# Every fourth one-hot step of a sorted summing pass made by ScalarE instead of VectorE

## The chip, the cores and the metric

The kernel runs on one core of one Trainium2 chip. The metric is the device time of one execution in microseconds (us). A core has five engines with a queue each: TensorE (PE, its weight loads PEld), VectorE (DVE), ScalarE (ACT), GpSimd (POOL) and SyncE (SP), which here only issues transfers.

## The reference

Four graph layers in a row on 12,500 nodes and 200,000 edges, each with a residual and a layer norm. The change lies in the third layer:

```python
def _L2_gnn_ref(x, edge_index, edge_attr, weight, bias):
    row, col = (edge_index[0], edge_index[1])
    alpha = jnp.concatenate([x[row], x[col]], axis=-1) @ weight
    alpha = edge_attr[:, None] * alpha
    sums = jax.ops.segment_sum(alpha, row, num_segments=num_node)
    counts = jax.ops.segment_sum(jnp.ones((row.shape[0],), dtype=alpha.dtype), row, num_segments=num_node)
    out = sums / jnp.maximum(counts, 1.0)[:, None]
    return out + bias
```

`row` is the source node of an edge, and the edges come sorted by their destination `col`. So the sum over `row` needs the edges in another order than they are in.

## The kernel before

The third layer has three parts. `pass_scatter` writes a row of 68 numbers for each edge (features times weight, weight, a one, and two tags: destination and source) to the DRAM tensor `scattered`, in the order of the source node's bucket, where a bucket is 128 nodes. It also sums the first 232 steps of that order on the side (`EARLY_STEPS`). `pass_sum` then does the other 353 steps (`LATE_STEPS`), and `node_sums` turns the sums into node rows.

A step of `pass_sum` is a pair of a group of 512 edges (4 tiles of 128, `B4`) and a bucket that has edges in it. Each step does this:

```python
dve.wait_ge(landed[b], loads(base))
...
act.load([at], s.pair_tile[0:1, bass.ds(q + EARLY_STEPS, 1)])
...
wait(sp, part_ready, q - ROUND + 1)
wait(sp, kept, q - ROUND + 1)
```

Of the kernel before, what the change touches and what calls it, by code (L numbers as in the profile page):

```python
# [21 lines left out]
ALU = mybir.AluOpType  # L22
ACT = mybir.ActivationFunctionType
AX_X = mybir.AxisListType.X

P = 128
# [9 lines left out]
B4 = 4  # L36
ROUND = 8
# [11 lines left out]
F = C + 2  # L49
SENT = F + 2  # L50
TAG = F
# [11 lines left out]
EARLY_STEPS = EARLY_GROUPS + NT - 1  # L63
LATE_STEPS = GROUPS_E - EARLY_GROUPS + NT - 1
# [50 lines left out]
def rounds(eng, tick, behind, between=None, total=NB):  # L115

    ahead = -(-behind // ROUND) if behind > ROUND else 1
    whole = total // ROUND
    for b in range(ahead * ROUND):
        tick(b // ROUND * ROUND, b % ROUND)  # L120
    if between is not None:
        between()
    with eng.Fori(ahead, whole) as r:
        base = r * ROUND
        for b in range(ROUND):
            tick(base, b)
    for b in range(total - whole * ROUND + behind):
        tick((whole + b // ROUND) * ROUND, b % ROUND)
# [31 lines left out]
def live(base, b, lag, total=NB):  # L160

    return not isinstance(base, int) or 0 <= base + b - lag < total

def wait(eng, sem, value):

    if not isinstance(value, int) or value > 0:
        eng.wait_ge(sem, value)  # L168
# [1585 lines left out]
def pass_sum(nc, s):  # L1754

    wk = Carver(s.work)
    onehot = wk.f32(2 * B4 * P).rearrange("p (r t n) -> p r t n", r=2, t=B4)
    ring = wk.f32(ROUND * B4 * SENT).rearrange("p (r t f) -> p r t f", r=ROUND, t=B4)  # L1760
    sums = s.arena[0:F, 0:NTP * P]
    names = ("onehot_ready", "part_ready", "added", "kept")
    onehot_ready, part_ready, added, kept = (s.sem("sum_" + n) for n in names)
    landed = [s.sem(f"sum_landed{k}") for k in range(ROUND)]
    PART = 0
    places = s.scattered.rearrange("(g p t) f -> p g (t f)", p=P, t=B4)

    def loads(base):

        return base * (16 // ROUND) + 16  # L1770

    biased = s.sem("sum_biased")

    with nc.Block() as block:
        @block.gpsimd
        def _(pool):
            for k in range(4):
                x = s.Xv[:, k * (NTP // 4):(k + 1) * (NTP // 4), 0:C]
                nc.gpsimd.tensor_tensor(x, x, s.bias.unsqueeze(1).broadcast_to((P, NTP // 4, C)), ALU.add).then_inc(biased, 1)
            pool.wait_ge(biased, 4)  # L1780

        @block.sync
        def _(sp):
            at = sp.alloc_register("sum_load_tile")
            group = sp.alloc_register("sum_load_group")

            def tick(base, b):
                q = base + b
                sp.load([at], s.pair_tile[0:1, bass.ds(q + EARLY_STEPS, 1)])
                sp.reg_alu(group, at, 2, ALU.logical_shift_right)  # L1790
                of = sp.snap(group, min_val=0, max_val=GROUPS_E - 1)
                wait(sp, part_ready, q - ROUND + 1)
                wait(sp, kept, q - ROUND + 1)
                sp.dma_start(ring[:, b].rearrange("p t f -> p (t f)"),
                             places[:, bass.ds(of, 1), :].rearrange("p g n -> p (g n)")).then_inc(landed[b], 16)
            rounds(sp, tick, 0, total=LATE_STEPS)
            for k in range(ROUND):
                sp.wait_ge(landed[k], 16 * (-(-(LATE_STEPS - k) // ROUND)))

        @block.tensor  # L1800
        def _(pe):
            def tick(base, b):
                q = base + b
                pe.wait_ge(onehot_ready, q + 1)
                wait(pe, added, q - 1)
                for i in range(B4):
                    m = nc.tensor.matmul(s.bank(PART + b % 2)[0:F, 0:P], ring[:, b, i, 0:F], onehot[:, b % 2, i, :],
                                         start=i == 0, stop=i == B4 - 1)
                m.then_inc(part_ready, 1)
            rounds(pe, tick, 0, total=LATE_STEPS)  # L1810

        @block.scalar
        def _(act):
            at = act.alloc_register("sum_keep_tile")

            def tick(base, b):
                q = base + b
                act.load([at], s.pair_tile[0:1, bass.ds(q + EARLY_STEPS, 1)])
                to = bass.ds(act.snap(at, min_val=0, max_val=(GROUPS_E - 1) * B4), B4)
                act.wait_ge(landed[b], loads(base))  # L1820
                wait(act, kept, q)
                nc.scalar.copy(s.sorted_weight[:, to], ring[:, b, :, C])
                nc.scalar.copy(s.sorted_dst[:, to], ring[:, b, :, TAG])
                nc.scalar.copy(s.sorted_src[:, to], ring[:, b, :, TAG + 1]).then_inc(kept, 1)
            rounds(act, tick, 0, total=LATE_STEPS)

        @block.vector
        def _(dve):
            v = nc.vector
            at = dve.alloc_register("sum_bucket")  # L1830

            def tick(base, b):
                q = base + b
                if live(base, b, 2, LATE_STEPS):
                    dve.load([at], s.pair_bucket[0:1, bass.ds(base + (b - 2 + EARLY_STEPS), 1)])
                    to = sums[:, bass.ds(dve.snap(dve.snap(at, min_val=0, max_val=NT) * P), P)]
                if live(base, b, 0, LATE_STEPS):
                    wait(dve, part_ready, base + (b - 1))
                    dve.wait_ge(landed[b], loads(base))
                    v.scalar_tensor_tensor(out=onehot[:, b % 2], in0=ring[:, b, :, TAG + 1:SENT].broadcast_to((P, B4, P)),  # L1840
                                           scalar=s.pair_first[:, bass.ds(q + EARLY_STEPS, 1)],
                                           in1=s.iota_row[:, :].unsqueeze(1).broadcast_to((P, B4, P)),
                                           op0=ALU.subtract, op1=ALU.is_equal).then_inc(onehot_ready, 1)
                if live(base, b, 2, LATE_STEPS):
                    dve.wait_ge(part_ready, base + (b - 1))
                    wait(dve, added, base + (b - 2))
                    v.tensor_tensor(to, s.bank(PART + b % 2)[0:F, 0:P], to, ALU.add).then_inc(added, 1)
            rounds(dve, tick, 2, total=LATE_STEPS)
            dve.wait_ge(added, LATE_STEPS)
# [296 lines left out]
def phases(nc, s, A, out):  # L2146
    with nc.cleanup_on_exit():
        prepare_gin(nc, s, A)
    with nc.cleanup_on_exit():
        pass_pna(nc, s, A)  # L2150
        node_pna_out(nc, s, A)
        node_pna_gru(nc, s, A)
    with nc.cleanup_on_exit():
        pass_scatter(nc, s, A)
        pass_sum(nc, s)
        node_sums(nc, s, A)
    with nc.cleanup_on_exit():
        pass_gather(nc, s, A, out)
# [88 lines left out]
```

## Time and profile before

| | |
|---|---|
| median of 3 runs | 9291.4 us (9289.82 to 9292.16) |
| the profiled execution, its own time | 9289.83 us |
| its span, first to last instruction | 9288.1 us |
| mean granted TensorE clock | 0.658 of full |
| busy: PE, DVE, POOL, ACT | 68%, 63%, 68%, 21% |
| `pass_sum` in the trace | first transfer issued at 6757.1 us, last add starts at 7188.0 us |

The profile gives for each group of instructions its busy time, the mean of one, and the idle time of its engine just before them with what ended it. An engine can be idle in that sense while its sequencer, marked with a q (SPq, ACTq, DVEq), runs register instructions, loads of numbers and waits. The profile's lines on waits name only a wait that something else ended; time that a sequencer spends on its own instructions is "issue", or is not named.

### The profile page before, as it was taken

How to read it: one execution, taken by the hardware profiler on the slowest of the kernel's cores; microseconds unless marked ns; L12 is line 12 of the kernel's file. 1: busy time of each engine (PE TensorE's matmuls, PEld its weight loads, DVE VectorE, ACT ScalarE, POOL GpSimd, SP SyncE). 2: the span in 40 equal slices, each digit the busy share in tenths (PEclk: the TensorE clock that was granted, in tenths of full speed). 3: DMA queues.
4: the chain of work that ended last, by engine and by line, in shares of the span. 5: the costliest groups of instructions: out<-in, count | busy, mean ns of one | idle time of the engine just before them, and what ended most of it. 6: DMA issues, size and time to landing. Idle time of an engine off the chain costs nothing. (4 is left out here: it accounts for less than half of the span.)

```text
span 9288.1 us, 179564 instructions
## 1 busy us (share of the span) xinstructions
PE 6362.2 (68%) x32196; PEld 5447.7 (59%) x32197; DVE 5867.5 (63%) x18151; ACT 1922.5 (21%) x7270; POOL 6271.8 (68%) x6482
## 2 busy tenths in 40 slices
PE   4544444788999999998644457666678566555567
PEld 3444444666777777777644346666567566544456
DVE  6655555667777777777755767777577644333344
ACT  0000000113444444444211111111123211111111
POOL 7777777746777777772277777777710577777775
PEclk8555555558999999999755555555599555555555
DMA  5111111212222222221112122333234111111121
GB/s 150 27 27 27 27 27 27 54 32 46 53 53 53 53 53 53 53 53 32 37 53 53 50 60 79 79 78 78 72 104 110 32 27 27 27 27 27 27 32 30
DMA packets 592139, 466.64 MB, mean 50 GB/s; under 512 B 270427, under 2 KB 482701, under 8 KB 591789
## 3 DMA queue, kind: packets, MB, share of 16 engines
q0 software_dynamic: 208464, 223.84, 12.4%
q1 hardware_dynamic: 359409, 228.62, 10.4%
q10 hardware_dynamic: 24172, 13.18, 0.5%
q8 instruction: 29, 0.48, 0.0%
q14 instruction: 65, 0.53, 0.0%
HBM read 377.08 MB, written 86.42 MB: 50 GB/s over the span
## 5 line engine op out<-in xcount | busy, mean ns | idle before, releaser
L1596 POOL DMA_INDIRECT scattered<-work x1664 | 1660.7, 998 | 846.7 <-issue 489.3
L1896 POOL DMA_INDIRECT work<-x_saved,work x1564 | 1483.0, 948 | 983.0 <-DMA work<-arena 506.6
L265 POOL DMA_INDIRECT work<-message_table,work x1664 | 1602.6, 963 | 633.2 <-issue 505.9
L571 POOL DMA_INDIRECT work<-in_x_dram,work x1564 | 1497.9, 958 | 487.3 <-issue 474.8
L1940 PE MATMUL psum<-work 128*128 x4680 | 1109.7, 426 | 816.9 <-SPq L1915 722.1
L1940 PEld LDWEIGHTS psum<-work 128*128 128x128 f32 x4680 | 1030.9, 329 | 900.1 <-issue 894.9
L662 PE MATMUL psum<-work 128*128 x3904 | 937.6, 423 | 755.3 <-SPq L469 691.8
L662 PEld LDWEIGHTS psum<-work 128*128 128x128 f32 x3904 | 865.3, 329 | 863.1 <-issue 860.0
L1662 PE MATMUL psum<-X,work 128*128 x3328 | 808.9, 421 | 751.5 <-DVE work L1734 708.1
L2011 DVE TENSOR_SCALAR work<-work,arena 128x128 f32<-128x128 f32 x2340 | 660.0, 358 | 990.3 <-PE psum L1940 810.9
L1662 PEld LDWEIGHTS psum<-X,work 128*128 128x128 f32 x3328 | 732.8, 324 | 877.2 <-issue 874.2
L845 DVE TENSOR_SCALAR work<-iota_row,arena 128x128 f32<-128x128 f32 x1952 | 547.5, 366 | 663.9 <-PE psum L662 629.7
L1148 DVE TENSOR_TENSOR arena<-psum,arena 128x256 f32 x1664 | 686.3, 412 | 250.4 <-issue 246.8
L1061 PE MATMUL psum<-work 128*128 128x256 f32 x3328 | 793.1, 381 | 2.0 <-ACT work L1104 2.0
L1061 PEld LDWEIGHTS psum<-work 128*128 128x128 f32 x3328 | 600.7, 190 | 76.2 <-issue 7.2
L1708 DVE SCALAR_TENSOR_TENSOR psum<-work,psum 128x106 f32<-128x106 bf16 (+2 forms) x1664 | 552.1, 332 | 103.8 <-issue 38.8
L1104 ACT ACTIVATE work<-psum,by_step 128x128 f32<-128x128 f32 x1664 | 474.3, 367 | 479.8 <-PE psum L1069 479.8
L1710 DVE SCALAR_TENSOR_TENSOR psum<-work,psum 128x106 f32<-128x106 bf16 (+2 forms) x1664 | 553.5, 333 | 0.0
L1964 ACT ACTIVATE work<-iota_row,arena 128x128 f32<-128x128 f32 x585 | 233.9, 400 | 1488.3 <-DVE work L2011 1416.4
L1173 DVE TENSOR_TENSOR_SCAN work<-work,psum 128x512 f32<-128x512 bf16 x416 | 527.8, 1269 | 0.1
L1078 PEld LDWEIGHTS psum<-X,work 128*128 128x128 f32 x3328 | 405.2, 192 | 138.9 <-issue 138.9
L1078 PE MATMUL psum<-X,work 128*128 x3328 | 462.3, 282 | 0.0
(336 smaller groups left out, 9505.3 us busy)
## 6 DMA issues: line engine op xcount, KB each, us to landing
work<-reset_rows SPq DMA_DIRECT2D x416, 128.0 KB, 3.2
work<-rel_rows SPq DMA_DIRECT2D x416, 128.0 KB
work<-scattered SPq DMA_DIRECT2D x353, 136.0 KB, 2.1
arena<-scattered SPq DMA_DIRECT2D x232, 136.0 KB
work<-message_table,work POOLq DMA_INDIRECT x1664
scattered<-work POOLq DMA_INDIRECT x1664
work<-in_x_dram,work POOLq DMA_INDIRECT x1564, 2.5
work<-x_saved,work POOLq DMA_INDIRECT x1564
```

Source lines behind the costliest of these rows:

```text
L265: pool.indirect_dma_start(ring_rows(b % RING, i), None, table, bass.IndirectOffsetOnAxis(ap=slots[:, b, i:i + 1], axis=0)).then_inc(landed ...
L571: pool.indirect_dma_start(ring[:, b, i, 0:C], None, A["x"], bass.IndirectOffsetOnAxis(ap=at(i), axis=0)).then_inc(landed[b], 16)
L662: m = nc.tensor.matmul(s.bank(PART + b % 2)[:, 0:C1], onehot[:, b % 2, i, :], ring_flat[:, bass.ds(of + i * C1, C1)], start=i == 0, stop=i ...
L1061: m = nc.tensor.matmul(s.bank(PART + b % 2 * 2, 2)[:, i * W4:(i + 1) * W4], onehot[:, (b - 4) % 4, i, :], parts[:, (b - 4) % 4, i, C:5 * C ...
L1078: m = nc.tensor.matmul(s.bank(MESSAGE)[:, i * C:(i + 1) * C], spread[:, (b - 1) % 2, i, :], s.X[:, bass.ds(tiles[i], C)], start=False, sto ...
L1148: v.tensor_tensor(to, s.bank(PART + b % 2 * 2, 2)[:, i * W4:(i + 1) * W4], to, ALU.add).then_inc(added, 1)
L1596: pool.indirect_dma_start(s.scattered, bass.IndirectOffsetOnAxis(ap=at, axis=0), rows[:, b, i, :], None).then_inc(sent[b], 16)
L1662: m = nc.tensor.matmul(s.bank(X_BANK + b % 2)[:, i * C1:(i + 1) * C1], spread[:, b % 2, i, :], s.X[:, bass.ds(tiles[i], C1)], start=True, ...
L1710: v.scalar_tensor_tensor(out=counter[:, window], in0=bucket_row[:, window], scalar=at, in1=counter[:, window], op0=ALU.is_equal, op1=ALU.a ...
L1896: pool.indirect_dma_start(ring[:, b, i, :], None, table, bass.IndirectOffsetOnAxis(ap=slots[:, b, i:i + 1], axis=0)).then_inc(landed[b], 16)
L1940: m = nc.tensor.matmul(s.bank(PART + b % 2)[:, 0:C], onehot[:, b % 2, i, :], ring_flat[:, bass.ds(of + i * C1, C)], start=i == 0, stop=i = ...
L2011: m = v.tensor_scalar(onehot[:, b % 2, i], numbers[:, b % 4], s.sorted_src[:, at], s.sorted_weight[:, at], ALU.is_equal, ALU.mult)
```

## The change

In each round of eight steps, steps 3 and 7 get their one-hots from ACT. In the 353 steps these are 88. ACT uses three operations: the offset of each edge, `first - source` (four numbers); the square of column number plus offset for each of the four tiles (`Square` with the offset as bias, 128 columns each); and `Relu(1 - 2 * square)` over all 512 columns, which is 1 where the square is 0 and 0 elsewhere. They go into a third place, `by_act`. ACT does this after the landing wait of the step and ahead of the step's three copies. DVE skips the one-hot in these steps, keeps its add, and uses its two places for the other three of four steps. Its waits on `part_ready` follow `BEFORE`.

```diff
-    onehot = wk.f32(2 * B4 * P).rearrange("p (r t n) -> p r t n", r=2, t=B4)
+    onehot, by_act = (wk.f32(n * B4 * P).rearrange("p (r t n) -> p r t n", r=n, t=B4) for n in (2, 1))
+    distance, offset = wk.f32(B4 * P).rearrange("p (t n) -> p t n", t=B4), wk.f32(B4)
...
+    ACT_MAKES = [b % 4 == 3 for b in range(ROUND)]
+    PLACE, BEFORE = (0, 1, 0, None, 1, 0, 1, None), (3, 3, 2, None, 3, 3, 2, None)
+    def steps_done(base, b):
+        return base + b // 4 * 4
...
-                pe.wait_ge(onehot_ready, q + 1)
+                if ACT_MAKES[b]:
+                    pe.wait_ge(act_ready, q + 1)
+                    ones = by_act[:, 0]
+                else:
+                    pe.wait_ge(onehot_ready, q + (2 if b % 4 == 2 else 1))
+                    ones = onehot[:, PLACE[b]]
...
                 act.wait_ge(landed[b], loads(base))
+                if ACT_MAKES[b]:
+                    nc.scalar.activation(offset, ring[:, b, :, TAG + 1], ACT.Identity, bias=s.pair_first[:, bass.ds(q + EARLY_STEPS, 1)],
+                                         scale=-1.0).then_inc(act_steps, 1)
+                    act.wait_ge(act_steps, steps_done(base, b) + 1)
+                    wait(act, part_ready, q - 3)
+                    for i in range(B4):
+                        m = nc.scalar.activation(distance[:, i, :], s.iota_row[:, :], ACT.Square, bias=offset[:, i:i + 1])
+                    m.then_inc(act_steps, 3)
+                    act.wait_ge(act_steps, steps_done(base, b) + 4)
+                    nc.scalar.activation(by_act[:, 0], distance, ACT.Relu, bias=1.0, scale=-2.0).then_inc(act_ready, 4)
                 wait(act, kept, q)
...
-                if live(base, b, 0, LATE_STEPS):
-                    wait(dve, part_ready, base + (b - 1))
+                if live(base, b, 0, LATE_STEPS) and not ACT_MAKES[b]:
+                    wait(dve, part_ready, base + (b - BEFORE[b] + 1))
```

```order
L1818 ISA
L1818 TENSOR_LOAD arena
L168 REGISTER_ALU
L1822 ISA
L1822 COPY arena<-work 128x4
L1823 ISA
L1823 COPY arena<-work 128x4
L1824 ISA
L1824 COPY arena<-work 128x4
```

And in a loop tick whose one-hot ACT makes, after the change:

```order
L1833 TENSOR_LOAD arena
L1838 ISA
L1838 ACTIVATE work<-work,arena 128x4
L1843 ACTIVATE work<-iota_row,work 128x128
L1843 ACTIVATE work<-iota_row,work 128x128 x3
L1845 REGISTER_ALU
L1846 ACTIVATE work<-work 128x512
L168 REGISTER_ALU
L1848 ISA
L1848 COPY arena<-work 128x4
L1849 ISA
L1849 COPY arena<-work 128x4
```

Six ACTIVATE instructions stand between the landing wait and the three copies. The first Square waits for the offset, and Relu waits for the last Square.

DVE's queue from step 2 to step 4 of a loop round after the change:

```order
L1866 SCALAR_TENSOR_TENSOR work<-work,arena,iota_row 128x512
L1873 ISA
L1873 TENSOR_TENSOR arena<-psum,arena 66x128
L1861 ISA
L1861 TENSOR_LOAD arena
...
L1873 ISA
L1873 TENSOR_TENSOR arena<-psum,arena 66x128
L1861 ISA
L1861 TENSOR_LOAD arena
L1866 ISA
L1866 SCALAR_TENSOR_TENSOR work<-work,arena,iota_row 128x512
```

Between the one-hot of step 2 and that of step 4 there are now two adds and no one-hot; SP's and POOL's queues are as they were.

## Rows read from the trace of the kernel before

**Rows 1.** The span, and busy time by engine in the steady part of pass_sum.

```profile
span 9288.1 us, 179564 instructions
...
core 0: us, PE busy (x) PEld busy (x) DVE busy (x) ACT busy (x) POOL busy (x), PEclk, DMA share, GB/s
...
6790.00:7180.00 390.00, 347.10 (x2634) 279.38 (x2634) 312.06 (x658) 130.09 (x978) 0.00 (x0) 1.00 0.42 116
```

**Rows 2.** Who waited for whom in pass_sum: SP's queue, DVE, ACT.

```profile
SPq L1794 <- PE psum L1807: 6.7, 5, 2.9
...
DVE work L1840 <- DMA work<-scattered: 79.1, 101, 49.2
DVE work L1840 <- PE psum L1807: 48.8, 168, 1.3
...
ACT arena L1822 <- DMA work<-scattered: 333.2, 351, 48.4
```

**Rows 3.** SP's queue from 6790 to 7180 us: durations in ns; the merged timeline.

```profile
L1789 SPq TENSOR_LOAD <-arena x326: 266/267/278, 6790.1 to 7179.4; - x163
...
L1794 SPq DMA_DIRECT2D work<-scattered x325: 345/346/354, 6790.8 to 7178.9; - x163
...
DMA to landing us min/median/max: 1.9/2.1/2.4
...
6800.37 378.89 SPq L1794 DMA_DIRECT2D work<-scattered  x317
```

**Rows 4.** Timeline of PE, DVE and SP in the loop.

```profile
6952.34 0.75 DVE L1840 SCALAR_TENSOR_TENSOR work<-work,arena,iota_row 128x512 f32<-128x512 f32 x1 [0.17 <-PE psum L1807]
...
6953.40 0.85 PEld L1807 LDWEIGHTS psum<-work 128*66 128x66 f32 x8 [0.27 <-DVE work L1840]
...
6954.64 0.75 DVE L1840 SCALAR_TENSOR_TENSOR work<-work,arena,iota_row 128x512 f32<-128x512 f32 x1 [0.17 <-PE psum L1807]
```

**Rows 5.** ACT's timeline: ticks 3 and 4 of the start, then a loop's end.

```profile
6762.17 0.20 ACT L1822 COPY arena<-work 128x4 f32 x1 [0.49 <-DMA work<-scattered]
...
6762.38 0.19 ACT L1824 COPY arena<-work 128x4 f32 x1
6762.95 0.20 ACT L1822 COPY arena<-work 128x4 f32 x1 [0.38 <-DMA work<-scattered]
...
6954.77 0.20 ACT L1824 COPY arena<-work 128x4 f32 x1
6955.77 0.20 ACT L1822 COPY arena<-work 128x4 f32 x1 [0.81 <-DMA work<-scattered]
```

**Rows 6.** ACT elsewhere: timeline of four in a row, a wait on itself, two groups.

```profile
7272.76 1.28 ACT L1964 ACTIVATE work<-iota_row,arena 128x128 f32<-128x128 f32 x4 [4.17 <-PEq L2153]
...
3000.89 1.14 ACT L1104 ACTIVATE work<-psum,by_step 128x128 f32<-128x128 f32 x4 [1.15 <-PE psum L1069]
...
4284.30 0.43 ACT L1306 ACTIVATE work<-work 128x256 f32<-128x256 f32 x1
4284.76 0.51 ACT L1308 ACTIVATE work<-work,eps_col 128x256 f32<-128x256 f32 x1
...
L1116 ACT ACTIVATE work<-work 128x256 f32<-128x256 f32 x416 | 173.6, 417 | 0.0
...
L1981 ACT ACTIVATE work<-work,eps_col 128x4 f32<-128x4 f32 x25 | 7.4, 297 | 46.7 <-DVE work L2040 46.7
```

**Rows 7.** Start of pass_sum: POOL's bias adds, DVE and PE, by timeline.

```profile
6756.53 14.46 POOL L1779 TENSOR_TENSOR X<-X,work 128x1600 f32<-128x1600 f32 x4 [8.36 <-POOLq L1548]
...
6767.93 3.60 DVE L1840 SCALAR_TENSOR_TENSOR work<-work,arena,iota_row 128x512 f32<-128x512 f32 x1
...
6768.15 1.94 PE L1807 MATMUL psum<-work 128*66 128x128 f32 x8 [2.05 <-DVE arena L1847]
```

**Rows 8.** End of pass_sum: the last issue and the last add.

```profile
7183.46 0.34 SPq L1794 DMA_DIRECT2D work<-scattered  x1
...
7188.01 0.29 DVE L1847 TENSOR_TENSOR arena<-psum,arena 66x128 f32 x1 [0.71 <-PE psum L1807]
```

**Rows 9.** Busy time and granted clock in two stretches of the second layer.

```profile
4419.00:4436.00 17.00, 12.77 (x58) 11.43 (x56) 7.86 (x35) 4.50 (x9) 0.00 (x0) 0.80 0.04 16
4463.00:4555.00 92.00, 73.49 (x429) 64.89 (x428) 74.92 (x241) 43.97 (x98) 0.00 (x0) 0.95 0.00 0
```

More of the change, by code:

```diff
@@ L1758, in pass_sum @@
     wk = Carver(s.work)
-    onehot = wk.f32(2 * B4 * P).rearrange("p (r t n) -> p r t n", r=2, t=B4)
+    onehot, by_act = (wk.f32(n * B4 * P).rearrange("p (r t n) -> p r t n", r=n, t=B4) for n in (2, 1))
+    distance, offset = wk.f32(B4 * P).rearrange("p (t n) -> p t n", t=B4), wk.f32(B4)
     ring = wk.f32(ROUND * B4 * SENT).rearrange("p (r t f) -> p r t f", r=ROUND, t=B4)
     sums = s.arena[0:F, 0:NTP * P]
-    names = ("onehot_ready", "part_ready", "added", "kept")
-    onehot_ready, part_ready, added, kept = (s.sem("sum_" + n) for n in names)
+    names = ("onehot_ready", "act_ready", "act_steps", "part_ready", "added", "kept")
+    onehot_ready, act_ready, act_steps, part_ready, added, kept = (s.sem("sum_" + n) for n in names)
     landed = [s.sem(f"sum_landed{k}") for k in range(ROUND)]
@@ L1803, in tick @@
                 q = base + b
-                pe.wait_ge(onehot_ready, q + 1)
+                if ACT_MAKES[b]:
[4 more added lines that the diff above has]
+                    ones = onehot[:, PLACE[b]]
                 wait(pe, added, q - 1)
                 for i in range(B4):
-                    m = nc.tensor.matmul(s.bank(PART + b % 2)[0:F, 0:P], ring[:, b, i, 0:F], onehot[:, b % 2, i, :],
+                    m = nc.tensor.matmul(s.bank(PART + b % 2)[0:F, 0:P], ring[:, b, i, 0:F], ones[:, i, :],
                                          start=i == 0, stop=i == B4 - 1)
@@ L1836, in tick @@
                     to = sums[:, bass.ds(dve.snap(dve.snap(at, min_val=0, max_val=NT) * P), P)]
-                if live(base, b, 0, LATE_STEPS):
-                    wait(dve, part_ready, base + (b - 1))
+                if live(base, b, 0, LATE_STEPS) and not ACT_MAKES[b]:
+                    wait(dve, part_ready, base + (b - BEFORE[b] + 1))
                     dve.wait_ge(landed[b], loads(base))
-                    v.scalar_tensor_tensor(out=onehot[:, b % 2], in0=ring[:, b, :, TAG + 1:SENT].broadcast_to((P, B4, P)),
+                    v.scalar_tensor_tensor(out=onehot[:, PLACE[b]], in0=ring[:, b, :, TAG + 1:SENT].broadcast_to((P, B4, P)),
                                            scalar=s.pair_first[:, bass.ds(q + EARLY_STEPS, 1)],
                                            in1=s.iota_row[:, :].unsqueeze(1).broadcast_to((P, B4, P)),
-                                           op0=ALU.subtract, op1=ALU.is_equal).then_inc(onehot_ready, 1)
+                                           op0=ALU.subtract, op1=ALU.is_equal).then_inc(onehot_ready, 2 if b % 4 == 2 else 1)
                 if live(base, b, 2, LATE_STEPS):
```

## The prediction

> **What bounds the pass now.** I read first the stretch of the pass by engine: from 6790 to 7180 us PE is busy 347 of 390 us, DVE 312, ACT 130, at the full granted clock, which is 2.4 GHz [rows 1]. That looks like PE and DVE in turn, with an idle ACT that could help. The second view, who waited for whom, speaks against it. ACT waits for the landing of the transfer in 351 of 353 steps, and DVE still in 101 [rows 2]. A ring of eight places should hide a transfer that lands 2.1 us after its issue [rows 3], if SP were ahead. So I looked at SP's own queue. It waits for PE in five steps only, 6.7 us in all [rows 2], which leaves 348 steps in which nothing holds it. Yet its 317 issues from 6800.37 on take 378.89 us, and less the 0.35 us of the last one that is 378.54 / 316 = **1.198 us a step, 9.59 us a round of eight** [rows 3]. A load of a number (0.267 us), the issue itself (0.346 us) and register instructions between them fill it [rows 3]. SP is the bound of the pass: each step's data lands when the others are just about ready for it.
>
> Close behind is the loop of the two one-hot places: one-hot at 6952.34, weight loads of its step at 6953.40, the next one-hot into the same place at 6954.64, released by PE [rows 4]. That is 2.30 us for two steps, 1.15 us a step. So even a perfect relief of DVE has only 1.198 - 1.15 us to show, and SP keeps that.
>
> **What the change removes.** Of the 353 one-hots of 0.75 us on DVE [rows 4] 88 go, 66 us of DVE's time. I cost this at nothing, because DVE's relief lies behind SP's pace. The third place also opens the loop of two places; nothing again, for the same reason. Only at the start is DVE the path: POOL's bias adds run from 6756.53 for 14.46 us, and one-hots are slow beside them: the one at 6767.93, step 3, takes 3.60 us [rows 7]. That one is now ACT's, made long before. PE does step 2 from 6768.15 for 1.94 us [rows 7], so step 3 can run from 6770.1 to 6772.0 instead of from about 6771.9. This advances SP's held issues by some 1.8 us.
>
> **What it adds to ACT.** First a round of ACT without it, if no data had to be waited for. Start to start, the shortest tick is 6762.95 - 6762.17 = 0.78 us [rows 5], in the written-out start. A loop tick has one more register instruction and an addition where the start has a wait. I take 0.83 us (bounds 0.80 and 0.85). The loop's turn costs 1.00 us from the last copy to the next first one (6954.77 to 6955.77), against 0.57 plus the register instruction (6762.38 to 6762.95) [rows 5]: 0.36 us more. Round: 8 x 0.83 + 0.36 = 7.0 us, 2.6 us less than SP's 9.59. So each of the two makings of a round may take 1.3 us of ACT's queue before ACT becomes the bound.
>
> One making, in the order of the queue:
> - Register instruction and dispatch of the offset: 0.09 us, the part between two copies' starts being 0.10 (estimate).
> - The offset, 128x4 with a bias from SBUF: its like takes 0.297 us [rows 6] (L1981). Bounds 0.20 (a copy, rows 5) and 0.30.
> - ACT's wait for its own result: 4284.30 + 0.43 to 4284.76 is 0.03 us [rows 6]. It comes twice, 0.06 us. The first Square has a second wait, on PE (`part_ready`, one extra queue instruction); with it I take 0.12 us. PE was done with the last ACT-made step some 3 us before, so that wait holds nothing up.
> - Four Squares of 128x128 with a bias from SBUF: four such instructions in a row on the same `iota_row` take 1.28 us [rows 6] (L1964). The lower bound is 1.14 us, four from PSUM [rows 6] (L1104).
> - Relu of 128x512: 0.417 us for 256 columns and 0.197 for 4 give some 0.64 us. The engine is free for the copies 0.53 us after its start, if it overlaps the next by 0.1 as copies do. Meanwhile ACT's sequencer issues the three copies and runs the next tick's register work and number load, together 0.9 to 1.0 us of work that the tick has in any case. So Relu costs the queue nothing but its dispatch, 0.01 to 0.02 us. If the sequencer could not run ahead, 0.53 us more: the upper bound.
>
> Sum: 0.09 + 0.30 + 0.12 + 1.28 + 0.01 = **1.80 us a making**, bounds 1.53 (0.09 + 0.20 + 0.09 + 1.14 + 0.01) and 2.33. The room was 1.3. A round of ACT becomes 7.0 + 3.6 = **10.6 us against SP's 9.59**. ACT, idle for two thirds of the pass, becomes its bound, because a step's copies and PE's step 3 or 7 stand behind six instructions of a latency chain. Queued behind it: `kept`, for which SP waits eight steps on, and `act_ready`, for which PE waits and through PE the adds and one-hots of DVE.
>
> The Trainium skill, page ScalarE: Activation LUTs, Rules for kernel authors, says to use VectorE and not ScalarE for relu, add and mul. By the rows here one making is 2.3 to 2.4 us on ACT with Relu, against 0.75 us on DVE, so the rule holds for the price; whether it holds for the time depends on whose queue has room, which is the sum above.
>
> **The path with the change.** ACT's tick 7 cannot square before PE is done with step 3 at about 6772.1. Squares and dispatch take it to 6773.4, and tick 8 copies 1.0 us later, at 6774.4. Its data have long landed from there on, since SP is now ahead. Then 43 rounds of 10.6 us = 455.8, so tick 352 copies at 7230.2. Step 351's one-hot is complete 0.4 us before that; PE's steps 351 and 352 take 1.1 and 0.9 us, the last add's wait and dispatch 0.3, waits between them 0.2: the last add starts at 7232.3 instead of 7188.0 [rows 8]. That is **+44 us**. Against the profiled execution's own 9289.83 us this gives **9334 us**; the median of the runs shown, 9291.4, is 1.6 above that execution. What follows the pass is moved and not changed.
>
> Bounds: with 1.53 us a making and ticks of 0.80 the round is 9.8, and the pass ends 10 us later (9300). With 2.33 and ticks of 0.85 the round is 11.8, 95 us later (9385).
>
> **Rivals.**
> (a) *SP stays the bound, no change.* The mechanism is SP's queue of 1.198 us a step [rows 3]; it decides if a making takes under 1.3 us of ACT's queue. PE would then get steps 3 and 7 some 1.6 us later than now, after which three steps at 0.9 to 1.1 us catch up within four of SP's steps. The start gives 1.8 us, the end takes 0.9 (PE's step 351 waits for the late one-hot): 9289 us. For it: ACT's busy share is 130 of 390 us [rows 1], and 88 makings add at most 2.3 x 88 = 202, which fits by busy time alone. Against: the queue, where the number load and register work lie between the copies, and the chain of dependent results. Four Squares alone are 1.28 us.
> (b) *TensorE's clock falls.* PE would be bunched: three or four steps, then a pause of about 1.0 us for ACT's one-hot. PE's busy share goes from 89% to about 4.0 / 5.3 = 75%. One stretch of the second layer with 80% ran at a granted 0.95, one with 75% at 0.80 [rows 9], after which I cannot exclude it. At 1.2 GHz a step of PE takes 1.94 us alone [rows 7] against 1.198 now: up to 353 x 0.74 = +260 us, 9550, less where it rises again. Against: at half speed PE would at once be busy all the time. The Trainium skill, page TensorE: Matmul & The Clock Gate, section A second HAM failure mode, tells of a kernel whose short pauses between groups of matmuls, with PSUM banks cycled, made the clock go up and down; that is this rival.
> (c) *Faster.* The pass has at most SP's five held issues to give, 6.7 us [rows 2], which is under what can be told. It would take a faster SP, or what follows starting at a luckier moment.
>
> **Chances.** A measurement of this kernel can tell about 0.2%, 18.6 us, from no change. ACT as bound: 0.80, of which 0.78 is above that. (a): 0.11. (b): 0.06. (c) or anything else: 0.03. Slower 0.78 + 0.06 = 0.84; within 0.2% 0.02 + 0.11 = 0.13; faster 0.03. The forecast is the likeliest case's 9334. The range is that case's own with its bounds, 9300 to 9385; it leaves out (a), (b) and (c), 2 in 10.
>
> **What would show it.** Right: ACT's wait for the landing nearly gone from 333 us; SP's queue now waiting for ACT or PE in most steps, its issues 1.3 us apart instead of 1.198; a round of 10.6 us; four Squares at 1.28 us; PE's largest wait on ACT's Relu, about 1 us each in 88 steps; clock 1.00 in the stretch. Wrong: SP's issues still 1.198 us apart (then a); a granted clock under 0.9 between 6790 and 7180 (then b); a round of 11.8 (then the sequencer does not run ahead of Relu). A round right in size with another part in it (a tick over 0.9, or an own wait over 0.1) would be the right sum by luck.

## The result and the profile after

| | before | with the change |
|---|---|---|
| median | 9291.4 us (9289.73 to 9294.1, 5 runs) | 9343.65 us (9340.24 to 9347.28, 5 runs) |
| the profiled execution, its own time | 9289.83 us | 9343.65 us |
| its span | 9288.1 us | 9341.9 us |
| `pass_sum`, first issue to start of the last add | 431.0 us | 482.3 us |

The ratio is 1.0055, with a 95% interval of 1.0044 to 1.0067: slower by 0.55%, 52 us, where 44 were forecast. Of the 53.8 us between the two spans 51.3 lie in the pass; it starts 1.4 us later in this execution, and what follows it takes 1.1 us more.

The first view is again who waited for whom, in the steady part from 6790 to 7180 us, with the line numbers of the changed kernel (L1846 is Relu, L1850 ACT's last copy, L1866 DVE's one-hot, L1822 PE):

```profile
PEld psum L1822 <- ACT work L1846: 99.2, 73, 1.5
ACT arena L1848 <- ACT arena L1850: 83.6, 217, 0.4
PE psum L1822 <- ACT work L1846: 81.7, 73, 1.2
DVE work L1866 <- PE psum L1822: 74.7, 108, 0.9
DVE arena L1873 <- PE psum L1822: 41.7, 72, 0.8
...
ACT work L1838 <- issue: 26.8, 72, 0.4
```

ACT's wait for the landing of a transfer [rows 2] is gone from this list. It is idle behind its own last copy and ahead of the offset (L1838), for 0.4 us at most each time, while its sequencer loads the next number. The one who waits is PE, for Relu, in each of the 73 steps of this stretch that ACT makes, 1.1 us each. DVE waits for PE.

SP's queue, the bound before, now takes 379.74 us for 283 issues instead of 378.89 for 317 [rows 3]:

```profile
6799.66 379.74 SPq L1803 DMA_DIRECT2D work<-scattered  x283
```

Less the last one's 0.35 us that is 379.39 / 282 = 1.345 us an issue instead of 1.198. Its waits are named too:

```profile
SPq L1803 <- PE psum L1822: 42.6, 70, 0.8
```

The stretch by engine, where [rows 1] has ACT at 130 of 390 us:

```profile
6790.00:7180.00 390.00, 281.82 (x2317) 249.06 (x2315) 233.61 (x508) 270.52 (x1304) 0.00 (x0) 1.00 0.38 104
```

ACT is busy 271 us of 390, 69%, and is the bound. By busy time alone one would still see room. The granted clock is 1.00, 2.4 GHz, although PE's busy share fell from 89% to 72%.

ACT's timeline of four steps without the loop's turn; compare with the ticks in [rows 5]:

```profile
6950.85 0.30 ACT L1838 ACTIVATE work<-work,arena 128x4 f32<-128x4 f32 x1 [0.37 <-issue]
6951.19 1.28 ACT L1843 ACTIVATE work<-iota_row,work 128x128 f32<-128x128 f32 x4
6952.56 0.63 ACT L1846 ACTIVATE work<-work 128x512 f32<-128x512 f32 x1
6953.09 0.18 ACT L1848 COPY arena<-work 128x4 f32 x1
...
6953.64 0.20 ACT L1848 COPY arena<-work 128x4 f32 x1 [0.17 <-ACT arena L1850]
6953.83 0.20 ACT L1849 CAST arena<-work 128x4 f32 x1
...
6954.55 0.20 ACT L1848 COPY arena<-work 128x4 f32 x1 [0.42 <-ACT arena L1850]
...
6955.38 0.20 ACT L1848 COPY arena<-work 128x4 f32 x1 [0.43 <-ACT arena L1850]
...
6956.15 0.30 ACT L1838 ACTIVATE work<-work,arena 128x4 f32<-128x4 f32 x1 [0.37 <-issue]
```

Offset to offset it is 6956.15 - 6950.85 = 5.30 us, forecast were 4 x 0.83 + 1.80 = 5.12. A round is 10.77 us: tick 8 copies at 6775.79 and tick 352 at 7239.06, so 463.27 / 43. The short distance from 6953.09 to 6953.64 (0.55 instead of 0.83 us) shows that the sequencer had run ahead of the engine: the next tick's number was loaded while Relu and the copies behind it ran.

### The profile page after: what moved, and what is told of

The parts are those of the page before. It is cut to its first block and busy times, and to the rows that moved or that the text cites. A ratio compares the mean times of both kernels' runs of the same rounds, so it can differ in the third digit from the quotient of the medians.

```text
span 9341.9 us, 180218 instructions
## 1 busy us (share of the span) xinstructions
PE 6322.4 (68%) x32196; PEld 5437.6 (58%) x32197; DVE 5819.3 (62%) x18063; ACT 2112.1 (23%) x7798; POOL 6272.6 (67%) x6482
## 5 line engine op out<-in xcount | busy, mean ns | idle before, releaser
L1662 PE MATMUL psum<-X,work 128*128 x3328 | 802.2, 418 | 759.7 <-DVE work L1734 714.7
L1634 ACT COPY work<-arena 128x4 int32 (+1 forms) x416 | 80.9, 195 | 1751.7 <-DMA scattered<-work 1705.3
```

The costliest lines, as they stand in the source:

```text
L1662: m = nc.tensor.matmul(s.bank(X_BANK + b % 2)[:, i * C1:(i + 1) * C1], spread[:, b % 2, i, :], s.X[:, bass.ds(tiles[i], C1)], start=True, ...
```

## The experiments

Two theories from the prediction stand against each other. *Queue*: the longest instruction queue sets the pass's pace, SP's 9.59 us a round before, ACT's 10.77 after. *Latency or engine*: what counts is PE and DVE, with their places and hand-overs, and the late one-hot of ACT. Each run below was compared with the kernel before on its own chip; where medians differ between chips, the ratios are to be read. The rounds are medians of the distance of eight steps, taken from the traces.

**1. The relief alone.** ACT makes nothing; PE takes the third place, set to zero once.

```diff
-                    pe.wait_ge(act_ready, q + 1)
+                    pe.wait_ge(act_ready, 1)
+                    pe.wait_ge(landed[b], loads(base))
...
-                if ACT_MAKES[b]:
-                    nc.scalar.activation(offset, ring[:, b, :, TAG + 1], ACT.Identity, bias=s.pair_first[:, bass.ds(q + EARLY_STEPS, 1)],
...
-                    nc.scalar.activation(by_act[:, 0], distance, ACT.Relu, bias=1.0, scale=-2.0).then_inc(act_ready, 4)
...
+            v.memset(by_act, 0.0).then_inc(act_ready, 1)
```

> The change's relief without its cost: ACT makes nothing, PE multiplies steps 3 and 7 of a round by a third place that is set to zero once, so their sums are left out. DVE still skips these 88 one-hots. Theory (SP's queue sets the pace, 9.59 us a round of eight): the steady pass is as before; the start gives up to 7 us. 9284 to 9292 us, SP's issues 1.198 us apart. Rival (PE and DVE with their two places set the pace): the opened loop gives 0.3 us and more a making, 9240 to 9265.

9286.62 us, ratio 0.9996 (0.9987 to 1.0006), round 9.59 us. With 88 one-hots off DVE and at no cost elsewhere the pass keeps its pace. The relief is worth nothing that can be measured. The pass takes 429.0 us instead of 431.0 in the trace, which is about the 1.8 us forecast for its start.

**2. One step in eight.** `ACT_MAKES` is true for step 7 of the round alone; places, waits and counts follow.

```diff
-    ACT_MAKES = [b % 4 == 3 for b in range(ROUND)]
-    PLACE, BEFORE = (0, 1, 0, None, 1, 0, 1, None), (3, 3, 2, None, 3, 3, 2, None)
+    ACT_MAKES = [b == 7 for b in range(ROUND)]
+    PLACE, BEFORE = (0, 1, 0, 1, 0, 1, 0, None), (2, 4, 2, 2, 2, 2, 2, None)
```

> ACT makes the one-hots of one step in eight instead of one in four. Theory (ACT's queue is full): its round is 7.0 + 1.9 = 8.9 us, under SP's 9.59, so SP sets the pace again and all of the loss is gone: 9287 to 9295 us. Rival (each late one-hot costs PE about 0.6 us, whatever ACT's load): half of the loss stays, 9315 to 9320.

9288.84 us, ratio 0.9998 (0.9989 to 1.0008), round 9.59. Half of the makings, and not half but all of the loss is gone. So there is a threshold, as a queue with room has, and no price per late one-hot.

**3. The same work with a lighter queue.** ACT still makes two steps a round, but loads four numbers at once.

```diff
-                act.load([at], s.pair_tile[0:1, bass.ds(q + EARLY_STEPS, 1)])
-                to = bass.ds(act.snap(at, min_val=0, max_val=(GROUPS_E - 1) * B4), B4)
+                if b % 4 == 0:
+                    act.load(ats, s.pair_tile[0:1, bass.ds(q + EARLY_STEPS, 4)])
+                to = bass.ds(act.snap(ats[b % 4], min_val=0, max_val=(GROUPS_E - 1) * B4), B4)
```

> The change as it is, but ACT reads the numbers of four steps with one load instead of four. Its engine does the same work. Theory (register work and number loads in ACT's queue count): six loads of eight go, at 0.38 us with their address, ACT's round is 10.77 - 2.3 = 8.5 us, under SP's 9.59: 9287 to 9295 us. Rival (the latency of the six dependent instructions ahead of PE costs the time): unchanged, 9340 to 9347.

9287.78 us, ratio 0.9998 (0.9988 to 1.0007), round 9.59. This is the sharpest of the runs. The engine does exactly what it does in the change; only six of eight number loads of its sequencer are gone, and with them the whole 52 us. The busy times in this run:

```profile
6790.00:7170.00 380.00, 320.39 (x2554) 272.74 (x2553) 253.01 (x560) 292.85 (x1432) 0.00 (x0) 1.00 0.43 116
```

ACT is busier than in the change, 293 of 380 us or 77%, and no longer the bound.

**4. Is Relu covered?** Relu over 128 of 512 columns; the sums of three tiles of four are left out in these steps. The place is set to zero once, ahead of the pass.

```diff
-                    nc.scalar.activation(by_act[:, 0], distance, ACT.Relu, bias=1.0, scale=-2.0).then_inc(act_ready, 4)
+                    nc.scalar.activation(by_act[:, 0, 0], distance[:, 0], ACT.Relu, bias=1.0, scale=-2.0).then_inc(act_ready, 4)
```

> The change with Relu over 128 columns instead of 512, so 0.3 us instead of 0.63; the one-hots of three of four tiles stay zero, and their sums are left out. Theory (ACT's sequencer runs ahead of Relu, so its length is covered): the round stays 10.7 to 10.8 us, 9340 to 9348 us. Rival (Relu's length lies in ACT's queue): 0.32 us less a making, 0.64 a round, 28 us: 9312 to 9320.

9338.23 us, ratio 1.0053 (1.0037 to 1.0070), round 10.69 us, which is just under what was expected. Relu took 0.31 instead of 0.63 us, and the round lost 0.08 of the 0.64 that it would have lost without cover.

```profile
6946.90 0.31 ACT L1850 ACTIVATE work<-work 128x128 f32<-128x128 f32 x1
6947.12 0.18 ACT L1852 COPY arena<-work 128x4 f32 x1
...
6947.90 0.20 ACT L1852 COPY arena<-work 128x4 f32 x1 [0.40 <-ACT arena L1854]
```

ACT's timeline of this run (its L1850 is Relu, L1852 the first copy): the next tick's first copy comes 1.00 us after Relu's start, with the full Relu it is 1.08 (6952.56 to 6953.64). What Relu no longer takes shows as idle time, 0.40 us instead of 0.17, while the sequencer loads the next number. In the other half of the round, with the loop's turn behind the making, the distance is 1.35 us in both kernels.

**5. SP's queue in the kernel before, lighter.** One load of four numbers on SP.

```diff
-                sp.load([at], s.pair_tile[0:1, bass.ds(q + EARLY_STEPS, 1)])
-                sp.reg_alu(group, at, 2, ALU.logical_shift_right)
+                if b % 4 == 0:
+                    sp.load(ats, s.pair_tile[0:1, bass.ds(q + EARLY_STEPS, 4)])
+                sp.reg_alu(group, ats[b % 4], 2, ALU.logical_shift_right)
```

> The kernel before, with SP reading four numbers with one load. Theory (SP is the bound before, the two-place loop of one-hot and matmuls close behind): SP's round falls from 9.59 to about 7.4 us, the loop of 1.15 us a step takes over, 9.2 to 9.3 us a round: 13 to 17 us gained, 9274 to 9279 us. Rival (SP's queue was never the bound): no change, 9289 to 9293.

9281.2 us, ratio 0.9991 (0.9982 to 1.0000), round 9.27 us instead of 9.59. By time alone that is at the edge of what can be told; by the trace the pass took 421.8 us instead of 431.0. The round is as forecast, but 13 to 17 us were expected of the pass, and 9 came; 43 rounds at 0.32 us are 14 us, and where the other 5 went is not traced. DVE no longer waits for a transfer in 6850 to 7100 us, and in 109 of its steps for PE, the two-place loop:

```profile
DVE work L1841 <- PE psum L1808: 41.1, 109, 0.5
```

**6. Four places on DVE in the kernel before.** `r=4`, `onehot[:, b % 4]`, and `wait(dve, part_ready, base + (b - 3))`.

> The kernel before with four places for one-hots on DVE instead of two, nothing else. Theory (SP's queue sets the pace, the two-place loop is only second): 9285 to 9291 us, less only by what SP is held at the start. Rival (the two-place loop is the bound): a step falls to about 1.0 us, 9225 to 9240.

9286.42 us, ratio 0.9997 (0.9988 to 1.0006), round 9.59. Together with run 5: SP's queue is the bound of the kernel before, and the two places are the next one, 0.04 us a step behind it.

**7. SP's lighter queue with the change.** The edit of run 5 on the changed kernel.

> The change, with SP reading four numbers with one load. Theory (with the change ACT is the bound and SP only waits): no change, 9340 to 9347 us. Rival (SP still takes part in the pace): faster by over 10 us.

9339.1 us, ratio 1.0055 (1.0040 to 1.0070), round 10.77. SP has nothing to do with the pace any more. From 6800 to 7100 us it waits for both PE and ACT:

```profile
SPq L1795 <- PE psum L1808: 54.3, 130, 0.6
...
SPq L1804 <- PE psum L1823: 61.1, 112, 0.8
SPq L168 <- ACT arena L1851: 38.7, 56, 0.8
```

The first line is of run 5, the other two are of this run: there SP waits for PE's two-place loop, here also for ACT's `kept`.

**8. Both queues lighter with the change.** The edits of runs 3 and 5 together.

> The change, with SP and ACT reading four numbers with one load each. SP's round is some 7.4 us, ACT's 10.77 - 6 x 0.38 = 8.5. Theory (the longest queue sets the pace): ACT is the bound again, at 8.4 to 8.6 us a round, and the pass is 43 x 2.25 = 97 us shorter than with the change: 9240 to 9250 us. So the change's idea pays once the queues of SP and ACT have room. Rival (the late one-hot of ACT costs PE more once the pace is fast): a round of 9 us or more, 9265 or more.

9270.27 us against 9303.59 of the kernel before on this chip, ratio 0.9963 (0.9949 to 0.9977), round 8.74. So the same 88 one-hots of ACT that cost 0.55% are part of a kernel that is 0.37% faster than the one before. But 9240 to 9250 us were expected, some 40 to 50 us less than before, and it is 33 us less. The round is 0.24 above the expected 8.5. The trace shows ACT as the bound once more: it waits for no transfer, and its offsets are 4.23 us apart without the loop's turn and 4.51 with it, 8.74 in sum:

```profile
6953.38 0.30 ACT L1840 ACTIVATE work<-work,arena 128x4 f32<-128x4 f32 x1
...
6957.61 0.30 ACT L1840 ACTIVATE work<-work,arena 128x4 f32<-128x4 f32 x1
...
6962.12 0.30 ACT L1840 ACTIVATE work<-work,arena 128x4 f32<-128x4 f32 x1
```

So six loads of eight gave 10.77 - 8.74 = 2.03 us, 0.34 each and not 0.38.

**9. All one-hots on DVE, four places, lighter SP and ACT.** The edits of runs 3, 5 and 6 on the kernel before.

> A version meant to beat both: all one-hots on DVE in four places, SP and ACT read four numbers with one load. Theory: SP's round is about 7.4 us, ACT's 4.8, DVE's 8 x 0.95 and the loop's turn about 8.0, PE's 8 x 0.9 to 1.0; so DVE or PE becomes the bound at 8.0 us a round, 43 x 1.6 = 69 us gained: 9215 to 9235 us. Rival (something else, such as the transfers at 136 KB a step, holds it near 1.15): 9270 or more.

9250.94 us, ratio 0.9962 (0.9946 to 0.9977), round 8.61. It beats both kernels, but by little more than half of what I expected (37 us, not 54 to 74). It is as fast as run 8 without any one-hot of ACT. SP and ACT were no longer in the way; DVE's one-hots were 1.0 us apart, and the second of these has no named wait:

```profile
6950.90 0.75 DVE L1842 SCALAR_TENSOR_TENSOR work<-work,arena,iota_row 128x512 f32<-128x512 f32 x1 [0.16 <-PE psum L1808]
6951.57 0.28 DVE L1849 TENSOR_TENSOR arena<-psum,arena 66x128 f32 x1
6951.91 0.75 DVE L1842 SCALAR_TENSOR_TENSOR work<-work,arena,iota_row 128x512 f32<-128x512 f32 x1
```

I had looked at DVE's engine time and not at its queue, which loads a bucket number per step too. It was the same mistake of reading that the prediction had avoided for ACT and SP.

**10. DVE loads four numbers too.**

```diff
-                    dve.load([at], s.pair_bucket[0:1, bass.ds(base + (b - 2 + EARLY_STEPS), 1)])
...
+                    if b % 4 == 2:
+                        dve.load(ats, s.pair_bucket[0:1, bass.ds(base + (b - 2 + EARLY_STEPS), 4)])
...
```

> The version with four places on DVE, and now DVE reads four bucket numbers with one load too. In the run before it a round was 8.61 us where 8.0 was expected, DVE's one-hots were 1.0 us apart where the engine needs 0.95, and its loop's turn took 0.4 us. Theory (DVE's own number load held it): 8.0 to 8.2 us a round, 43 x 0.5 = 21 us less than that run: 9225 to 9235 us. Rival (PE's pace, or its hand-over with DVE, holds it at 1.0 us a step): unchanged, 9246 to 9256.

9231.72 us against 9303.59, ratio **0.9923** (0.9906 to 0.9939), round 7.87: 0.77% faster than the kernel before, 1.3% faster than with the change. One-hots come 0.87 us apart in a row (6951.34 from 6950.47):

```profile
6950.47 0.75 DVE L1843 SCALAR_TENSOR_TENSOR work<-work,arena,iota_row 128x512 f32<-128x512 f32 x1 [0.23 <-issue]
6951.14 0.28 DVE L1850 TENSOR_TENSOR arena<-psum,arena 66x128 f32 x1
6951.34 0.74 DVE L1843 SCALAR_TENSOR_TENSOR work<-work,arena,iota_row 128x512 f32<-128x512 f32 x1
...
6850.00:7100.00 250.00, 238.27 (x2036) 218.12 (x2035) 227.05 (x508) 101.19 (x762) 0.00 (x0) 1.00 0.51 142
```

The last line is the stretch from 6850 to 7100 us by engine: PE is busy 238 of 250 us. That alone does not make PE the bound. In run 9, with a round of 8.61, it is busy as long for fewer matmuls (1860 instead of 2036):

```profile
6850.00:7100.00 250.00, 238.41 (x1860) 197.07 (x1858) 219.57 (x465) 92.78 (x699) 0.00 (x0) 1.00 0.48 129
```

**11. Does the change's idea add something there?** One step in eight by ACT in the version of run 10.

> Four places on DVE, four numbers a load on SP, ACT and DVE, and one step in eight made by ACT. Theory (DVE is the bound of the version without it, ACT has room: 4.8 + 1.9 = 6.7 us a round): one one-hot less on DVE takes 0.5 to 0.7 us from its round: 7.4 to 7.7 us, 9205 to 9215 us. Rival (PE's pace is next): no faster than the version without it.

9231.68 us, ratio 0.9922 (0.9906 to 0.9939), round 7.87. The theory missed, and the rival's time came out: DVE is busy 209 us instead of 227, PE still 238, and the time does not move.

```profile
6850.00:7100.00 250.00, 238.15 (x2033) 218.31 (x2032) 208.80 (x476) 167.90 (x951) 0.00 (x0) 1.00 0.51 141
```

Relief of DVE is again worth nothing. That PE's own pace is now the bound is not shown. From 6800 to 7100 us PE's weight loads wait for DVE's one-hot twice a round, some 0.8 us of the 7.87, in run 10 (first line) and as much in this run (second line):

```profile
PEld psum L1808 <- DVE work L1843: 30.1, 76, 0.5
...
PEld psum L1823 <- DVE work L1869: 30.6, 77, 0.5
```

What makes these one-hots late was not followed.

## Why the prediction came out as it did

- **SP as the bound before**: right, by runs 5 and 6. **The two-place loop as second**, forecast at 1.15 us a step: 9.27 / 8 = 1.16 in run 5.
- **The relief at nothing**: right, run 1.
- **ACT's tick of 0.83 us**: right (6954.55 to 6955.38).
- **A making of 1.80 us**: too small by 0.18, and nearly all of that lies behind Relu's start. From the offset's start to Relu's it is 6952.56 - 6950.85 = 1.71 us, forecast were 0.30 + 0.12 + 1.28 = 1.70. ACT's two waits for itself took 0.04 and 0.09 us of this, about the 0.12 that both were given. From Relu's start to the next tick's first copy it is 1.08 us, forecast 1.0; run 4, with 1.00 there, shows that this is the part of Relu that is not covered. Another 0.08 us lies in the tick after that, which takes 0.91 instead of 0.83: its second copy starts 0.19 us after the first (6953.64 to 6953.83) where 0.10 is usual. Why, and where the last 0.01 us is, was not traced.
- **The loop's turn of 0.36 us**: too large. The other half of a round takes 10.77 - 5.30 = 5.47 us, so the turn costs 0.17; it comes right behind a making and is covered by Relu in part. The two errors, 0.36 us too little for two makings and 0.19 too much for the turn, partly cancel by luck and leave 10.77 for 10.6 us; 43 x 0.17 = 7 us are all of the difference between 44 and 51 us in the pass. The prediction named a tick over 0.9 us as a sign of luck: only the one tick of 0.91 behind a making is over it, the others take 0.83.
- **Relu covered**: right but for 0.08 us a round, run 4.
- **The start**: tick 8 was forecast at 6774.4, with the 1.4 us by which the pass starts later 6775.8; it was 6775.79.
- **Rival (a)** fell: a making took 1.98 us (5.30 - 4 x 0.83), and the room was 1.3. Run 2 shows the case in which it would have held, with one making in a round. Its argument from busy shares is what run 3 refutes, where ACT is busier and not the bound.
- **Rival (b)** fell: the granted clock was 1.00 at a busy share of 72%, where 75% was forecast. The Trainium skill (TensorE: Matmul & The Clock Gate, A second HAM failure mode) tells of a kernel whose clock went up and down with short pauses between groups of matmuls. The trace does not show that for these pauses of 1.1 us in each fourth step: the clock stayed at 1.00.
- **One of the signs was wrong**: I expected SP to be held in most steps. It waited 70 times in the 390 us, 0.6 us each, about one issue in four; between them it goes at its own pace.
- **The rule against relu on ScalarE** (Trainium skill, ScalarE: Activation LUTs, Rules for kernel authors): the page says to leave relu to VectorE, and that was the right direction here. Runs 2 and 3 show its limit in this kernel: ACT's one-hots cost no time while its queue has room. They gained none either where DVE had four places and light queues beside it (run 9 against run 8, run 11 against run 10).

## What to carry to other kernels

An engine that is busy a third of the time can be full: what its sequencer does between instructions (loads of numbers into registers, address work, the loop's turn) is in no busy share. Here ACT's idle time behind its own last copy was 83.6 of 390 us, a fifth of a queue that had no time left. Before work is moved onto an idle-looking engine, add up its queue per round and compare it with the round's pace. And find the queue that sets the pace first; here it was the one that only issues transfers, and one load of four numbers in place of four loads, on three queues, with two more places, gave 0.77% where moving the arithmetic lost 0.55%.

## What the runs showed of the hardware that was not expected

A load of four numbers into registers costs hardly more than a load of one. SP's in run 10 took 302 ns, against 267 for one number in [rows 3] (durations in ns, smallest, median, largest):

```profile
L1790 SPq TENSOR_LOAD <-arena x63: 294/302/306, 6851.8 to 7095.9; - x63
```

In two timelines a wait of ACT for its own result cost 0.03 to 0.04 us (offset to first Square, 6950.85 + 0.30 to 6951.19, and [rows 6]), and 0.09 us between the last Square and Relu (6951.19 + 1.28 to 6952.56), where the queue has an instruction of its own for the wait.
